# Quantised cross attention in a decoder kernel: three pairs of banks for scores, one for turned weights, one for mixes and half turns, and the loop over head pairs written out

## The chip, the cores and the metric

The kernel runs on one core of a Trainium2 chip. The metric is the device time of one execution in microseconds (us), and lower is better. Engines are TensorE (PE in the profile, PEld for its weight loads), VectorE (DVE), ScalarE (ACT), GpSimd (POOL) and SyncE (SP). They run side by side, each through its own instructions in order, and wait for each other on semaphores.

## The reference, cut to what matters

The program is a decoder of two layers: gated delta rule, rotary cross attention, expert attention, causal attention, quantised cross attention, ternary feed forward. The change is in the fifth part alone, 16 heads of width 16 over 1024 queries and 1024 keys:

```python
q = _fq_sym(q, axis=-1)          # whole numbers from -127 to 127, times a scale
k = _fq_sym(k, axis=-1)
v = _fq_sym(v, axis=2)
attn = jnp.einsum('bhqd,bhkd->bhqk', q, k)
attn = jax.nn.softmax(attn.astype(jnp.float32), axis=-1)
attn = _fq_unsigned(attn, axis=-1)     # round(x / (max / 255)) * (max / 255)
out = jnp.einsum('bhqk,bhkd->bhqd', attn, v)
out = jnp.transpose(out, (0, 2, 1, 3)).reshape(B, N, C)
return out @ Wp + bp
```

## The kernel before, in words

`quantized_cross_attention` works on pairs of heads, `hp` from 0 to 7. A pair has 16 **units**, u from 0 to 15: head `u // 8` of the pair, and batch `u % 8`, which is a block of 128 queries against all 1024 keys. There are 128 units in all; the text counts them through as n = 16 hp + u where that is easier. Each unit goes through seven steps, and the text calls them by these letters:

- **S**, scores, TensorE, line 2716: two matmuls of 128x512 into two banks of PSUM. Before, units use banks 0 and 1 or banks 2 and 3 in turn.
- **M**, maxima, VectorE, line 2934: the largest score of each row.
- **bias**, GpSimd, line 2681: the maxima times the scale of the queries, as a shift for the exponential.
- **E**, exponential, ScalarE, line 2830: all 1024 scores to `e`, with their sum (a second, short record of the same line).
- **R**, rounding, VectorE, line 2939: `e` to whole numbers in `e_big`, bf16.
- **T**, turn of the weights, TensorE, line 2728: eight 128x128 transposes into one bank. Before, banks 4 and 5 in turn.
- **K**, keep, the turned weights from PSUM to `e_t`: on ScalarE (line 2837) in eleven units of a pair, on VectorE (line 2943) in units 1, 4, 7, 10 and 13 (`ON_VECTOR`).

After that TensorE makes the **mix** of the unit (line 2743, eight small matmuls with the values into bank 6 for the first head and bank 7 for the second), and after the eighth mix of a head VectorE copies the bank out (line 2947, the **mix copy**). Once in a pair TensorE turns the queries (before u = 4) and the keys (before u = 6) of the next pair with eight transposes each, through bank 7 (line 2692). ScalarE copies them out whole: the queries with one copy of 1024 columns (line 2820, `keep_q`), the keys with two copies on 64 partitions each (lines 2824 and 2825, `keep_k`).

Every engine's order is written out by hand in its `pair` function. In unit u:

- TensorE: turns if due, S(u+2), T(u), mix(u-1). S(u+2) waits for E(u), which frees its two banks.
- ScalarE: E(u+1), K(u), then `keep_q` in unit 4 and `keep_k` in unit 6.
- VectorE: R(u), M(u+2), K(u) if it is one of the five; the mix copy of the first head at the end of unit 10, that of the second at the end of unit 2 of the next pair.
- GpSimd: the biases, one after another, without a loop.

Pairs 0 and 7 are written out. Pairs 1 to 6 are a loop of three turns (`pairs_of`, `eng.Fori`) on TensorE, ScalarE and VectorE, and the places they read are computed in registers (`bass.ds`).

Of the kernel before, what the change touches and what calls it, by code (L numbers as in the profile page):

```python
# [8 lines left out]
ALU = mybir.AluOpType  # L9
ACT = mybir.ActivationFunctionType  # L10
# [2556 lines left out]
def quantized_cross_attention(core, wq_dram, bq_dram, wp_dram, bp_dram, keys):  # L2567
# [13 lines left out]
    UNITS = 2 * B  # L2581
    psum, bank, xt, ident = core.psum, core.bank, core.xt, core.ident
    with ExitStack() as ctx:
# [20 lines left out]
        top, bias = ([sb(f"{n}{i}", [128, 1]) for i in range(2)] for n in ("top", "bias"))  # L2604
# [8 lines left out]
        qt_made, kt_made, qt_kept, kt_kept = (sem(n) for n in ("qt_made", "kt_made", "qt_kept", "kt_kept"))  # L2613

# [7 lines left out]
        TURN_Q, TURN_K = 4, 6  # L2622
        ON_VECTOR = (1, 4, 7, 10, 13)

        def wait_kept(eng, hp, u):
# [7 lines left out]
        def pairs_of(eng, pair):  # L2633

            pair(0, 0, True, True)
            with eng.Fori(0, PAIRS // 2 - 1) as i:
                pair(2 * i + 1, 1, False, True)
                pair(2 * i + 2, 0, False, True)
            pair(PAIRS - 1, 1, False, False)
# [17 lines left out]
        with nc.Block() as block:  # L2657
# [9 lines left out]
            def _(pool):  # L2667
# [8 lines left out]
                def shift(hp, u):  # L2676

                    p, j = u // B, u % B
                    pool.wait_ge(top_ready, UNITS * hp + (u + 1))
                    at = hp * 2 + p + j * HEADS  # L2680
                    nc.gpsimd.tensor_scalar(bias[u % 2][:], top[u % 2][:], q_neg[:, at:at + 1], LN255,  # L2681
                                            ALU.mult, ALU.add).then_inc(bias_ready, 1)

                for hp in range(PAIRS):
                    for u in range(UNITS):
                        shift(hp, u)

            @block.tensor
            def _(pe):
# [7 lines left out]
                def turn_k(hp):  # L2697
                    pe.wait_ge(qt_kept, hp + 1)
                    turn(k_part, core.bank_bf(7), hp, kt_made)
# [9 lines left out]
                def scores(hp, s, u, first=False):  # L2709
                    p, j = u // B, u % B  # L2710
                    if u == 0:
                        pe.wait_ge(kt_kept, hp + 1)
                    if not first:
                        pe.wait_ge(exp_done, UNITS * hp + u - 1)
                    for half in range(HALVES):
                        mm = nc.tensor.matmul(bank[2 * (u % 2) + half], q_t[s][:, j * S:(j + 1) * S],  # L2716
                                              k_own[s][p][:, half * BANK:(half + 1) * BANK],
                                              start=True, stop=True)
                    mm.then_inc(s_made, 1)

                def turn_probs(hp, u, first=False):
                    pe.wait_ge(round_ready, UNITS * hp + (u + 1))
                    if u > 1:
                        wait_kept(pe, hp, u - 2)
                    elif not first:
                        wait_kept(pe, hp - 1, UNITS + u - 2)
                    for m in range(B):
                        mm = nc.tensor.transpose(core.bank_bf(4 + u % 2)[:, m * 128:(m + 1) * 128],  # L2728
                                                 e_big[u % 2][:, m * 128:(m + 1) * 128], core.ident_bf[:])
                    mm.then_inc(t_made, 1)  # L2730

                def mix(hp, u, first=False, more=True):

                    p, j = u // B, u % B
                    wait_kept(pe, hp, u)
                    if j == 0 and p == 0 and not first:
                        pe.wait_ge(pv_kept, 2 * hp - 1)
                    if j == 0 and p == 1:
                        pe.wait_ge(kt_kept, hp + 2 if more else hp + 1)
                        if not more:  # L2740
                            pe.wait_ge(pv_kept, 2 * hp)
                    for m in range(B):
                        mm = nc.tensor.matmul(bank[6 + p][:, j * D:(j + 1) * D], e_t[u % 2][:, m, :],
                                              v_int[:, m, bass.ds(hp * 2 * D + p * D, D)], start=(m == 0), stop=(m == B - 1))
                    if j == B - 1:
                        mm.then_inc(pv_made, 1)

                def pair(hp, s, first, more):

                    for u in range(UNITS):  # L2750
                        if more and u == TURN_Q:
                            pe.wait_ge(kt_kept, hp + 1)
                            if not first:
                                pe.wait_ge(pv_kept, 2 * hp)
                            turn(q_int, core.bank_bf(7), hp + 1, qt_made)
                        if more and u == TURN_K:
                            turn_k(hp + 1)
                        if u + 2 < UNITS:
                            scores(hp, s, u + 2)
                        elif more:  # L2760
                            scores(hp + 1, 1 - s, u + 2 - UNITS)
                        turn_probs(hp, u, first and u < 2)
                        if u > 0:
                            mix(hp, u - 1, first, more)
                        elif not first:
                            mix(hp - 1, UNITS - 1)
# [23 lines left out]
                scores(0, 0, 0, True)  # L2790
                pe.wait_ge(q_read, 4)
                scores(0, 0, 1, True)
                turn_first(1, qt_made)
                pe.wait_ge(qt_kept, 1)
                pairs_of(pe, pair)
                mix(PAIRS - 1, UNITS - 1)
# [20 lines left out]
            def _(act):  # L2817
                def keep_q(hp, s):
                    act.wait_ge(qt_made, hp + 1)
                    nc.scalar.copy(q_t[s][:], core.bank_bf(7)).then_inc(qt_kept, 1)  # L2820

                def keep_k(hp, s):
                    act.wait_ge(kt_made, hp + 1)
                    nc.scalar.copy(k_own[s][0][0:HW], core.bank_bf(7)[0:HW])
                    nc.scalar.copy(k_own[s][1][HW:2 * HW], core.bank_bf(7)[HW:2 * HW]).then_inc(kt_kept, 1)

                def exps(hp, u):
                    p, j = u // B, u % B
                    act.wait_ge(bias_ready, UNITS * hp + (u + 1))
                    nc.scalar.activation(e[u % 2][:], psum[:, 2 * (u % 2) * BANK:(2 * (u % 2) + 2) * BANK], ACT.Exp,  # L2830
                                         bias=bias[u % 2][:],
                                         scale=q_scale[:, bass.ds(hp * 2 + (p + j * HEADS), 1)],
                                         accum_out=total[:, bass.ds(hp * 2 + (p + j * HEADS), 1)]).then_inc(exp_done, 1)

                def keep_probs(hp, u):
                    act.wait_ge(t_made, UNITS * hp + (u + 1))
                    nc.scalar.copy(e_t[u % 2][:].rearrange("p m n -> p (m n)"), core.bank_bf(4 + u % 2)).then_inc(t_kept, 1)  # L2837

                def pair(hp, s, first, more):
                    for u in range(UNITS):  # L2840
                        if u + 1 < UNITS:
                            exps(hp, u + 1)
                        elif more:
                            exps(hp + 1, 0)
                        if u not in ON_VECTOR:
                            keep_probs(hp, u)
                        if more and u == TURN_Q:
                            keep_q(hp + 1, 1 - s)
                        if more and u == TURN_K:
                            keep_k(hp + 1, 1 - s)  # L2850

# [22 lines left out]
                exps(0, 0)  # L2874
                second_part(1)
                keep_first(1, qt_made, qt_kept)
                pairs_of(act, pair)
# [6 lines left out]
            def _(dve):  # L2884
# [47 lines left out]
                def maxima(hp, u):  # L2932
                    dve.wait_ge(s_made, UNITS * hp + (u + 1))
                    vec.tensor_reduce(top[u % 2][:], psum[:, 2 * (u % 2) * BANK:(2 * (u % 2) + 2) * BANK], AX.X,  # L2934
                                      ALU.max).then_inc(top_ready, 1)

                def rounds(hp, u):
                    dve.wait_ge(exp_done, UNITS * hp + (u + 1))
                    vec.tensor_scalar(e_big[u % 2][:], e[u % 2][:], ROUND, -ROUND, ALU.add, ALU.add).then_inc(round_ready, 1)  # L2939

                def keep_probs(hp, u):
# [397 lines left out]
```

## Time and profile before

| | |
|---|---|
| median of three runs | 1801.89 us (1801.33 to 1802.82) |
| the profiled execution | 1814.06 us, with a span of 1812.3 us from its first to its last instruction |
| mean granted clock of TensorE | 0.890 of full |
| first to last E of the stage | 1414.7 us to 1709.2 us, 128 of them |
| work left when the last E starts | K, mix, mix copy, then output projection, norm, feed forward |

The times in the views are microseconds from the start of the span, except a "mean" of one instruction, which is in nanoseconds. The busy time of an engine is the sum of its records. On VectorE and ScalarE the record of an instruction goes on for about 0.1 us after the next one has begun, so what one instruction takes away from its engine is read from start to start.

### The profile page before, as it was taken

To read this page: it belongs to the slowest core of one execution; us is meant where nothing else is said; L and a number is where in the kernel's file an instruction comes from. 1 tells how busy PE (TensorE), PEld (TensorE's weight loads), DVE (VectorE), ACT (ScalarE), POOL (GpSimd) and SP (SyncE) were. 2 spreads that over 40 slices of the span, in tenths; PEclk is the share of its full clock that TensorE was granted. 3 is DMA by queue.
4 is the path that set the end of the run, shared out by engine and by line. 5 is a ranking of instruction groups with operands and counts; after the bars stand their busy time and mean duration, and the time that the engine had idled before them with its cause. 6 is when DMAs were issued, how large, how long until landed. Compare 5 with 4: busy or idle time off the path is not lost. (4 is left out here: it accounts for less than half of the span.)

```text
span 1812.3 us, 28768 instructions
## 1 busy us (share of the span) xinstructions
PE 1459.7 (81%) x10767; PEld 992.3 (55%) x10823; DVE 1102.7 (61%) x1838; ACT 835.3 (46%) x1703; POOL 513.1 (28%) x720
## 2 busy tenths in 40 slices
PE   6739999999986578979998869999997567676535
PEld 4427777778874233344444657777776344444323
DVE  4778888986425557546523233334335888888866
ACT  3336555664433245531101014434443788988734
POOL 1699999998801610000000000000001111111100
PEclk9869999998778679979999989999998898988867
DMA  3221333213110440033231420001000000000000
GB/s 91 76 50 27 77 83 82 56 34 85 31 36 15 59 64 11 2 113 102 82 101 50 145 81 25 30 23 35 23 26 18 1 2 1 0 0 0 1 0 24
DMA packets 88873, 79.80 MB, mean 44 GB/s; under 512 B 57311, under 2 KB 71775, under 8 KB 88559
## 3 DMA queue, kind: packets, MB, share of 16 engines
q1 hardware_dynamic: 88271, 78.07, 16.7%
q8 instruction: 63, 1.03, 0.2%
q10 hardware_dynamic: 504, 0.41, 0.2%
q14 instruction: 35, 0.29, 0.1%
HBM read 64.43 MB, written 7.47 MB: 40 GB/s over the span
## 5 line engine op out<-in xcount | busy, mean ns | idle before, releaser
L426 POOL TENSOR_TENSOR a_x_blocks<-a_x_blocks,a_xt_blocks 64x31 f32<-64x31 f32 (+15 forms) x248 | 198.1, 799 | 19.4
L421 POOL TENSOR_TENSOR a_xt_blocks<-a_l_blocks,a_x_blocks 64x31 f32<-64x31 f32 (+15 forms) x248 | 176.3, 711 | 64.0 <-DMA a_l_blocks<-delta_blocks 44.1
L2182 PE MATMUL psum<-c_xw,c_w_qkv 128*128 128x512 f32 x384 | 165.3, 593 | 0.0
L2830 ACT ACTIVATE e_e<-psum,e_bias,e_q_scale 128x1024 f32<-128x1024 f32 x128 | 154.6, 1208 | 22.6 <-POOL e_bias L2681 21.3
L2934 DVE TENSOR_REDUCE e_top<-psum 128x1 f32<-128x1024 f32 x128 | 156.2, 1221 | 10.0 <-PE psum L2716 8.7
L2672 POOL MEMSET e_k_own<- 64x1024 bf16 x4 | 3.8, 945 | 554.7 <-POOLq L62 554.5
L2716 PE MATMUL psum<-e_k_own,e_q_t 128*128 128x512 bf16 x215 | 79.1, 439 | 64.2 <-ACT e_e L2830 60.4
L2681 POOL TENSOR_SCALAR e_bias<-e_top,e_q_neg 128x1 f32<-128x1 f32 x128 | 53.2, 415 | 261.7 <-DVE e_top L2934 261.7
L2182 PEld LDWEIGHTS psum<-c_xw,c_w_qkv 128*128 128x128 f32 x384 | 72.8, 190 | 91.2 <-issue 90.9
L2728 PEld LDWEIGHTS psum<-ident_bf,e_e_big 128*128 128x128 bf16 x1024 | 66.6, 106 | 102.3 <-DVE e_e_big L2939 99.7
L2412 PE MATMUL psum<-x_chan,d_w_qkv 128*128 128x512 f32 x256 | 116.3, 598 | 0.0
L2728 PE MATMUL psum<-ident_bf,e_e_big 128*128 128x128 bf16 x1024 | 89.3, 237 | 33.2 <-DVE e_e_big L2939 28.7
L1616 DVE TENSOR_REDUCE b_top<-psum 128x4 f32<-128x1024 f32 x64 | 77.6, 1222 | 50.6 <-PE psum L1388 50.1
L2939 DVE TENSOR_SCALAR e_e_big<-e_e 128x1024 bf16<-128x1024 f32 x128 | 88.2, 689 | 26.4 <-ACT e_e L2830 26.0
L2539 DVE TENSOR_TENSOR d_masked<-psum,causal 128x512 f32<-128x512 f32 x32 | 22.1, 691 | 123.2 <-PE psum L2441 123.2
L2837 ACT COPY e_e_t<-psum 128x1024 bf16<-128x1024 bf16 x88 | 88.7, 1008 | 13.5 <-PE psum L2728 12.4
L1551 ACT ACTIVATE b_probs<-psum 128x1024 f32<-128x1024 f32 x64 | 65.5, 1024 | 61.6 <-PE psum L1415 61.4
L2265 DVE TENSOR_TENSOR c_xw<-x_chan,c_mix 128x1024 f32<-128x1024 f32 x32 | 37.7, 1222 | 91.5 <-DMA c_mix<-expert_weights 80.3
L2510 ACT ACTIVATE d_probs<-d_masked,d_neg_top 128x128 f32<-128x128 f32 x128 | 49.7, 391 | 74.1 <-DVE d_neg_top L2545 74.1
L863 DVE SCALAR_TENSOR_TENSOR a_act_t<-a_pad,a_taps,a_act_t 128x1024 f32<-128x1024 f32 x48 | 74.0, 1541 | 1.7
L452 PE MATMUL psum<-x_chan,a_w_qk 128*128 128x512 f32 x128 | 73.7, 718 | 0.8 <-ACT a_act_t L685 0.8
L2412 PEld LDWEIGHTS psum<-x_chan,d_w_qkv 128*128 128x128 f32 x256 | 46.9, 193 | 47.6 <-issue 47.5
(431 smaller groups left out, 3202.6 us busy)
## 6 DMA issues: line engine op xcount, KB each, us to landing
a_alpha<-delta_alpha SPq DMA_DIRECT2D x16, 512.0 KB, 5.2
c_mix<-expert_weights SPq DMA_DIRECT2D x16, 512.0 KB, 4.1
c_aw<-expert_weights SPq DMA_DIRECT2D x16, 512.0 KB, 3.9
c_w_qkv<-in_expert_qkv SPq DMA_DIRECT2D x16, 384.0 KB, 4.6
d_w_qkv<-in_heads_qkvo SPq DMA_DIRECT2D x16, 384.0 KB, 3.2
b_stack<-b_parts SPq DMA_DIRECT2D x90, 64.0 KB
a_w_qk<-in_delta_heads SPq DMA_DIRECT2D x8, 256.0 KB, 4.3
a_w_v<-in_delta_heads SPq DMA_DIRECT2D x8, 256.0 KB, 5.6
```

Source lines behind the costliest of these rows:

```text
L421: gp.tensor_tensor(outer[here, 0:below, 0:j + 1], l_blocks[here, j, j + 1:].unsqueeze(2).broadcast_to([LANES, below, j + 1]), x_blocks[her ...
L426: gp.tensor_tensor(x_blocks[here, j + 1:, 0:j + 1], x_blocks[here, j + 1:, 0:j + 1], outer[here, 0:below, 0:j + 1], ALU.subtract).then_inc ...
L863: vec.scalar_tensor_tensor(out=act_t[kind][:], in0=src, scalar=w, in1=act_t[kind][:], op0=ALU.mult, op1=ALU.add).then_inc(tapped_v, 1)
L1616: vec.tensor_reduce(top[:, t, :, 2 * g:2 * g + 2], two_banks(slot(k)).rearrange("p (f i m) -> p f i m", f=2, i=2), AX.X, ALU.max).then_inc ...
L2182: mm = nc.tensor.matmul(bank[2 * kind + half][:], w_slot[p][:, kind, ct, :], xw[p][:, ct, cols(half)], start=False, stop=True, skip_group_ ...
L2412: mm = nc.tensor.matmul(dst, w_slot[slot][:, kind, ct, :], xt[:, ct, cols(half)], start=(ct == 0), stop=(ct == CT - 1))
L2716: mm = nc.tensor.matmul(bank[2 * (u % 2) + half], q_t[s][:, j * S:(j + 1) * S], k_own[s][p][:, half * BANK:(half + 1) * BANK], start=True, ...
L2728: mm = nc.tensor.transpose(core.bank_bf(4 + u % 2)[:, m * 128:(m + 1) * 128], e_big[u % 2][:, m * 128:(m + 1) * 128], core.ident_bf[:])
L2830: nc.scalar.activation(e[u % 2][:], psum[:, 2 * (u % 2) * BANK:(2 * (u % 2) + 2) * BANK], ACT.Exp, bias=bias[u % 2][:], scale=q_scale[:, b ...
L2837: nc.scalar.copy(e_t[u % 2][:].rearrange("p m n -> p (m n)"), core.bank_bf(4 + u % 2)).then_inc(t_kept, 1)
L2934: vec.tensor_reduce(top[u % 2][:], psum[:, 2 * (u % 2) * BANK:(2 * (u % 2) + 2) * BANK], AX.X, ALU.max).then_inc(top_ready, 1)
L2939: vec.tensor_scalar(e_big[u % 2][:], e[u % 2][:], ROUND, -ROUND, ALU.add, ALU.add).then_inc(round_ready, 1)
```

## The change

Scores get three slots (banks 0 and 1, 2 and 3, 4 and 5) by n % 3. All turned weights go through bank 6 (`TURNED`). Bank 7 (`MIXED`) takes the mixes of both heads in its first half, and in its second half four transposes at a time of the next pair's queries or keys: the turns are cut into halves, made at the end of units 2 and 4 (queries) and 10 and 12 (keys), and copied out by `keep_half` on ScalarE one unit later. The four engines' `pair` functions become `unit(n)`, and all 128 units are written out, with fixed places instead of registers.

The new order in unit n:

- TensorE: S(n+3), T(n), mix(n-1), half turn if due.
- ScalarE: E(n+1), K(n-1), half copy if due.
- VectorE: the mix copy first, if due (units 1 and 9), M(n+2), R(n), K(n-1) if it is one of the five.

The core of the diff:

```diff
-                def scores(hp, s, u, first=False):
-                    if not first:
-                        pe.wait_ge(exp_done, UNITS * hp + u - 1)
+                def scores(n):
+                    hp, p, j = who(n)
+                    if n == 0:
+                        pe.wait_ge(kt_kept, 1)
+                    elif n % UNITS == 0:
+                        pe.wait_ge(half_kept, len(TURNS) * hp)
+                    if n >= RING:
+                        pe.wait_ge(exp_done, n - RING + 1)
...
+                def turn_probs(n):
+                    pe.wait_ge(round_ready, n + 1)
+                    if n > 0:
+                        wait_kept(pe, n - 1)
                     for m in range(B):
-                        mm = nc.tensor.transpose(core.bank_bf(4 + u % 2)[:, m * 128:(m + 1) * 128],
+                        mm = nc.tensor.transpose(core.bank_bf(TURNED)[:, m * 128:(m + 1) * 128],
...
+                def mix(n):
+                    hp, p, j = who(n)
+                    wait_kept(pe, n)
+                    if j == 0 and n > 0:
+                        pe.wait_ge(pv_kept, 2 * hp + p)
+                    if halves_before(n + 1) > 0:
+                        pe.wait_ge(half_kept, halves_before(n + 1))
...
+                def unit(n):
+                    hp, u = divmod(n, UNITS)
+                    if n + RING < ALL:
+                        scores(n + RING)
+                    turn_probs(n)
+                    if n > 0:
+                        mix(n - 1)
+                    if hp + 1 < PAIRS and u in TURNS:
+                        at = TURNS.index(u)
+                        turn_half(q_int if at < 2 else k_part, hp + 1, at % 2)
...
+                def keep_half(hp, at):
+
+                    act.wait_ge(half_made, len(TURNS) * hp + at + 1)
+                    s, own = (hp + 1) % 2, slice(at % 2 * BANK, (at % 2 + 1) * BANK)
+                    if at < 2:
+                        nc.scalar.copy(q_t[s][:, own], half_turned()).then_inc(half_kept, 1)
+                    else:
+                        nc.scalar.copy(k_own[s][0][0:HW, own], half_turned()[0:HW])
+                        nc.scalar.copy(k_own[s][1][HW:2 * HW, own], half_turned()[HW:2 * HW]).then_inc(half_kept, 1)
...
+                def unit(n):
+                    hp, u = divmod(n, UNITS)
+                    if n + 1 < ALL:
+                        exps(n + 1)
+                    if n > 0 and (n - 1) % UNITS not in ON_VECTOR:
+                        keep_probs(n - 1)
+                    if hp + 1 < PAIRS and u - 1 in TURNS:
+                        keep_half(hp, TURNS.index(u - 1))
...
-                        rounds(hp, u)
-                        if u + 2 < UNITS:
-                            maxima(hp, u + 2)
-                        elif more:
-                            maxima(hp + 1, u + 2 - UNITS)
-                        if u in ON_VECTOR:
-                            keep_probs(hp, u)
-                        if u == B + 2:
-                            keep_mix(hp, 0)
-                        if u == 2 and not first:
-                            keep_mix(hp - 1, 1)
+                def unit(n):
+                    hp, u = divmod(n, UNITS)
+                    if u == B + 1:
+                        keep_mix(hp, 0)
+                    if u == 1 and hp > 0:
+                        keep_mix(hp - 1, 1)
+                    if n + 2 < ALL:
+                        maxima(n + 2)
+                    rounds(n)
+                    if n > 0 and (n - 1) % UNITS in ON_VECTOR:
+                        keep_probs(n - 1)
```

## Rows read from the trace of the kernel before

**Rows 1.** The exponential's line alone: count, ns min/median/max, first and last start.

```profile
L2830 ACT ACTIVATE e_e<-psum,e_bias,e_q_scale x128: 1193/1204/1232, 1414.7 to 1709.2; 128x1024 f32<-128x1024 f32 x128
```

**Rows 2.** Window of one head pair: length, busy by engine (PE, PEld, DVE, ACT, POOL), clock.

```profile
1508.34:1545.64 37.30, 25.28 (x301) 16.31 (x305) 32.56 (x40) 33.20 (x47) 6.33 (x16) 0.91 0.00 1
```

**Rows 3.** Waits of the stage: who waited for whom, us in total, times, longest.

```profile
ACT e_e L2830 <- POOL e_bias L2681: 21.3, 52, 4.6
```

**Rows 4.** Groups of instructions in the window of Rows 2: VectorE's K.

```profile
L2943 DVE COPY e_e_t<-psum 128x1024 bf16<-128x1024 bf16 x5 | 3.4, 680 | 0.0
```

**Rows 5.** Order of time in pair 0, written out: start, us, engine, line.

```profile
1424.31 1.22 DVE L2934 TENSOR_REDUCE e_top<-psum 128x1 f32<-128x1024 f32 x1
...
1424.45 0.62 PE L2728 MATMUL psum<-ident_bf,e_e_big 128*128 128x128 bf16 x8 [0.26 <-DVE e_e_big L2939]
...
1425.11 1.01 ACT L2837 COPY e_e_t<-psum 128x1024 bf16<-128x1024 bf16 x1 [0.22 <-PE psum L2728]
...
1425.44 0.68 DVE L2939 TENSOR_SCALAR e_e_big<-e_e 128x1024 bf16<-128x1024 f32 x1
1425.62 0.64 POOL L2681 TENSOR_SCALAR e_bias<-e_top,e_q_neg 128x1 f32<-128x1 f32 x1 [2.06 <-DVE e_top L2934]
1426.04 1.22 DVE L2934 TENSOR_REDUCE e_top<-psum 128x1 f32<-128x1024 f32 x1
...
1426.18 0.62 PE L2728 MATMUL psum<-ident_bf,e_e_big 128*128 128x128 bf16 x8 [0.48 <-DVE e_e_big L2939]
1426.29 1.21 ACT L2830 ACTIVATE e_e<-psum,e_bias,e_q_scale 128x1024 f32<-128x1024 f32 x1 [0.17 <-POOL e_bias L2681]
...
1426.64 0.35 PE L2743 MATMUL psum<-e_v_int,e_e_t 128*128 128x16 bf16 x8
...
1426.84 0.61 PE L2692 MATMUL psum<-ident_bf,e_q_int 128*128 128x128 bf16 x8
1427.35 0.27 POOL L2681 TENSOR_SCALAR e_bias<-e_top,e_q_neg 128x1 f32<-128x1 f32 x1 [1.10 <-DVE e_top L2934]
...
1427.48 1.00 ACT L2837 COPY e_e_t<-psum 128x1024 bf16<-128x1024 bf16 x1
1427.62 0.69 DVE L2939 TENSOR_SCALAR e_e_big<-e_e 128x1024 bf16<-128x1024 f32 x1 [0.36 <-ACT e_e L2830]
...
1427.64 0.61 PE L2716 MATMUL psum<-e_k_own,e_q_t 128*128 128x512 bf16 x2 [0.19 <-ACT e_e L2830]
1428.28 1.22 DVE L2934 TENSOR_REDUCE e_top<-psum 128x1 f32<-128x1024 f32 x1
...
1428.38 1.22 ACT L2830 ACTIVATE e_e<-psum,e_bias,e_q_scale 128x1024 f32<-128x1024 f32 x1
```

**Rows 6.** The same view, start of the stage: a copy of half the queries, then E(1).

```profile
1418.52 0.58 ACT L2867 COPY e_q_t<-psum 128x512 bf16<-128x512 bf16 x1 [0.72 <-PE psum L2782]
1419.00 1.21 ACT L2830 ACTIVATE e_e<-psum,e_bias,e_q_scale 128x1024 f32<-128x1024 f32 x1
```

**Rows 7.** The same view, ScalarE alone: a key copy on 64 partitions, then E.

```profile
1509.36 1.01 ACT L2825 COPY e_k_own<-psum 64x1024 bf16<-64x1024 bf16 x1
1510.39 1.21 ACT L2830 ACTIVATE e_e<-psum,e_bias,e_q_scale 128x1024 f32<-128x1024 f32 x1
```

**Rows 8.** The same view, end of the stage: last K, last mix, last mix copy.

```profile
1711.92 1.01 ACT L2837 COPY e_e_t<-psum 128x1024 bf16<-128x1024 bf16 x1 [0.21 <-PE psum L2728]
...
1712.98 0.38 PE L2743 MATMUL psum<-e_v_int,e_e_t 128*128 128x16 bf16 x8 [0.85 <-ACT e_e_t L2837]
1713.40 0.29 DVE L2947 COPY e_att<-psum 128x128 f32<-128x128 f32 x1 [2.20 <-PE psum L2743]
```

**Rows 9.** Windows of 4 us, TensorE alone: busy us, instructions, granted clock.

```profile
1546.00:1550.00 4.00, 0.99 (x16) 0.76 0.00 0
1550.00:1554.00 4.00, 3.84 (x37) 0.50 0.00 0
```

**Rows 10.** Order of time, TensorE alone: the first scores after a pair's key copies.

```profile
1549.44 0.63 PE L2716 MATMUL psum<-e_k_own,e_q_t 128*128 128x512 bf16 x1 [3.01 <-ACT e_e L2830]
```

More of the change, by code:

```diff
@@ L2603, in quantized_cross_attention @@
         e_t = [sb(f"e_t{i}", [128, B, 128], BF16) for i in range(2)]
-        top, bias = ([sb(f"{n}{i}", [128, 1]) for i in range(2)] for n in ("top", "bias"))
+        top, bias = ([sb(f"{n}{i}", [128, 1]) for i in range(RING)] for n in ("top", "bias"))
         total, inv = sb("total", [128, B * HEADS]), sb("inv", [128, B * HEADS])
@@ L2631, in wait_kept, with who, score_banks, row_of @@
                 eng.wait_ge(t_kept, (UNITS - len(ON_VECTOR)) * hp + (u - before + 1))
[L2633 to L2639, printed above, removed]
+        def who(n):
+            return n // UNITS, n % UNITS // B, n % B
+        def score_banks(n):
+            return psum[:, 2 * (n % RING) * BANK:(2 * (n % RING) + 2) * BANK]
+        def row_of(n):
+            hp, p, j = who(n)
+            return hp * 2 + p + j * HEADS
+        def half_turned():
+            return core.bank_bf(MIXED)[:, BANK:2 * BANK]
+        def halves_before(n):
+            hp, u = divmod(n, UNITS)
+            if hp >= PAIRS - 1:
+                return len(TURNS) * (PAIRS - 1)
+            return len(TURNS) * hp + sum(t < u for t in TURNS)
         def groups(t):
@@ L2727, in turn_probs @@
                     for m in range(B):
-                        mm = nc.tensor.transpose(core.bank_bf(4 + u % 2)[:, m * 128:(m + 1) * 128],
-                                                 e_big[u % 2][:, m * 128:(m + 1) * 128], core.ident_bf[:])
+                        mm = nc.tensor.transpose(core.bank_bf(TURNED)[:, m * 128:(m + 1) * 128],
+                                                 e_big[n % 2][:, m * 128:(m + 1) * 128], core.ident_bf[:])
                     mm.then_inc(t_made, 1)
[L2732 to L2741, printed above, removed]
+                def mix(n):
+                    hp, p, j = who(n)
+                    wait_kept(pe, n)
[3 more added lines that the diff above has]
+                        pe.wait_ge(half_kept, halves_before(n + 1))
@@ L2789, in _ @@
                 pe.wait_ge(q_read, 2)
-                scores(0, 0, 0, True)
+                scores(0)
                 pe.wait_ge(q_read, 4)
-                scores(0, 0, 1, True)
+                for n in range(1, RING):
+                    scores(n)
                 turn_first(1, qt_made)
                 pe.wait_ge(qt_kept, 1)
-                pairs_of(pe, pair)
-                mix(PAIRS - 1, UNITS - 1)
+                for n in range(ALL):
+                    unit(n)
+                mix(ALL - 1)
                 for half in range(HALVES):
@@ L2817, in _ @@
             def _(act):
[L2818 to L2833, printed above, removed]
@@ L2873, in _ @@
                 keep_first(0, q0_made, q0_kept)
-                exps(0, 0)
+                exps(0)
                 second_part(1)
                 keep_first(1, qt_made, qt_kept)
-                pairs_of(act, pair)
+                for n in range(ALL):
+                    unit(n)
+                keep_probs(ALL - 1)
                 for half in range(HALVES):
@@ L2966, in _ @@
-                maxima(0, 1)
+                maxima(0)
+                maxima(1)
                 units_q(1)
-                pairs_of(dve, pair)
+                for n in range(ALL):
+                    unit(n)
                 keep_mix(PAIRS - 1, 1)
```

125 lines of the change are left out of this document (51 added, 74 removed).

## The prediction

> **What bounds the kernel now.** I read the exponential's line first: 128 of them between 1414.7 and 1709.2 us [rows 1], so the stage runs at 2.3 us a unit, and the change touches nothing outside. The window of one pair [rows 2] then shows 37.30 us with VectorE at 32.56 and ScalarE at 33.20 us busy and TensorE at 25.28: two engines near nine tenths, neither full, so order and waits set the pace. The list of waits says which: ScalarE waits for the bias, 21.3 us in 52 places [rows 3]. The order of time [rows 5] shows the ring behind it. E(u) frees the banks for S(u+2), then follow M, bias and E(u+2), two units later.
>
> From the same rows I take distances **from start to start**, in code without a loop, with TensorE at full clock [rows 5]:
>
> - On ScalarE: E to next 1.20, K to next 0.89.
> - On VectorE: M to next 1.14, R to next 0.60. A K on VectorE lasts 0.68 [rows 4], to next 0.60 by the same overlap; a mix copy lasts 0.29 [rows 8], to next 0.20.
> - E to its R 1.33 and to the S it frees 1.36; S to M 0.64; R to T 0.74; T to K 0.66; T to the mix behind it 0.46; mix to what follows 0.20.
> - M to E with an R right behind M: 1.98.
> - K on ScalarE to the TensorE work that waits for it 1.06, mix to mix copy 0.42 [rows 8]; for a K on VectorE 0.73, its 0.68 and 0.05 for the signal.
>
> **What each part costs.**
>
> *ScalarE's own work.* Per pair before: 16 x 1.20 + 11 x 0.89 + 0.89 (queries) + 2 x 1.02 (keys, [rows 7]) = 31.9. After: a half copy of queries costs 0.48 [rows 6]; a half copy of keys on 64 partitions lasts 0.58 like that one, and since such copies do not overlap the next instruction [rows 7], two are 1.19. Bounds for the two: 2 x 0.48, if they overlap after all, and 2 x 1.02, the whole copies; 1.19 is nearest to the half row. Sum 19.2 + 9.8 + 0.96 + 2.38 = 32.3, 0.4 more. VectorE's own work stays at 16 x 1.74 + 5 x 0.60 + 2 x 0.20 = 31.2. So the pair can come down to 32.3 at best, and what decides is how many waits are left.
>
> *Third slot.* It gives S(n+3) a unit of lead, so the ring above has about 2 us of slack. That would remove the 21.3 us [rows 3], if nothing else made M late.
>
> *Mix copies.* They now stand at the head of VectorE's queue in units 1 and 9, ahead of M and R. The copy in unit 1 needs mix(15) of the pair before, which TensorE issues behind T(16), which with one bank needs K(15) out first. Queued behind it: M(3), R(1), and through them T(1) and E(3). The copy in unit 9 needs mix(7), behind T(8), which needs K(7) on VectorE.
>
> *Half turns in the mixes' bank.* A mix waits until the half turned before it is copied out, and S(16), the first scores of the next pair, waits for the last key half: H3, on ScalarE in unit 13 behind E(14) and K(12). Before, the keys were copied in unit 6, eight units ahead of need. Queued behind S(16) on TensorE: T(13), mix(12), S(17); on VectorE M(16), R(14), K(13), M(17).
>
> *The path through one pair*, each start from the distances above, from E(1) = 0 (the other operands of each step I worked out too; they come earlier):
>
> - K(15) 1.20, T(16) 2.25, mix(15) 2.71, mix copy 3.13. VectorE had been free since 1.50: **1.6 us idle**. M(3) 3.32, R(1) 4.46, M(4) 5.06, E(4) 7.04, where ScalarE alone would be at 5.38.
> - K(2) 8.24, first half of the queries 9.13, E(5) 9.61, K(3) 10.81, T(4) 11.86, mix(3) 12.32, second half turned 12.52, S(8) 12.75, M(8) 13.39.
> - VectorE in a row: M(9) 15.13, M(10) 16.98, R(8) 18.12, K(7) 18.72. T(8) 19.45, mix(7) 19.91, mix copy 20.33, **1.0 us idle** before it, M(11) 20.52, E(11) 22.50.
> - K(9) 23.70, T(10) 24.75, keys' first half turned from 25.41, copied 25.84 to 27.03, E(13) 27.03, K(11) 28.23, E(14) 29.12, K(12) 30.32, H3 31.21.
> - **S(16) 32.45**, when H3 is through (1.19 and 0.05). TensorE has had nothing since 30.4, VectorE nothing since 29.8. M(16) 33.09, R(14) 34.23, K(13) 34.83, M(17) 35.43, E(17) **37.41**.
>
> So a pair takes 37.4 us against 37.30 [rows 2]: of the 5.1 us over ScalarE's own 32.3, 3.3 come from the two mix copies and 1.8 from S(16). The waits for biases go, and waits for mixes and the key half stand in their place.
>
> *The loop.* Distances inside the loop are up to 0.1 us longer behind a bias; that gain is in the 1.98 already. No step of the path waits for a branch. Written out, TensorE's stream is longer to fetch; pair 0 is written out already and its order of time has no gap for it [rows 5], so I put nothing, and at most 1 us.
>
> *First and last pair, and the end.* Pair 0 has no mix copy in unit 1, so it is 2.1 us shorter: 35.3. Pair 7 has no halves and no S(16): E(1) to E(15) is 30.1 by the same walk. Then the one bank costs at the end: T(14) waits for K(13), T(15) for K(14), and K(15) starts 3.9 us after the last E, where it was 1711.92 - 1709.18 = 2.7 [rows 8]. From E(1) to the last K: 35.3 + 6 x 37.4 + 30.1 + 3.9 = 293.8, against 1711.92 - 1419.00 = 292.9 [rows 6, 8]: **+0.9 us**.
>
> *TensorE's clock.* Before, TensorE idles 3.01 us behind the key copies [rows 10], and its clock is at the lower of the two levels right after, 0.50 for 4 us [rows 9]; so this is in the 37.30. In the new order the idle time before S(16) is 2.0 us, with 1.1 to 1.7 us more in units 0 to 2 behind the mix copy. An idle time of 2 us is not in the trace; 3.01 is nearer to it than the 0.2 to 0.5 us between full-clock rows [rows 5], so I take the lower level there. At that level eight transposes take about 0.4 us more, and so do two scores: M(16) 0.4 later, K(14) and T(15) with it, 0.6 a pair in all, over seven pairs 4.2. Bounds: 0, if the clock holds, and 1.9 a pair if it is low in units 1 to 4 as well (S(3), mix(15) and S(8) each 0.4 later).
>
> Sum: 0.9 + 4.2 = **+5.1 us**. On the profiled execution, 1814.06, this gives 1819.2; on the median of the runs, 12 us lower because it was taken without a profile, **1807.0**.
>
> *The bias behind an R.* With R right behind M the bias takes 0.64 us, without it 0.27 [rows 5]. The new order puts an R behind nearly every M: E(4), E(11) and E(17) each come 0.37 later than without it, 1.1 us a pair, which the 1.98 contains; at 0.27 the sum would be 1.1 x 7 = 8 us lower. The Trainium skill (SBUF — State Buffer, section "SBUF: two separate sides") says that VectorE in its two-port mode and GpSimd hold a shared pair of ports for a whole instruction while the other is blocked, which speaks against this order; the trace agrees, with 0.64 against 0.27.
>
> **The rivals.**
>
> 1. *Clock holds.* The same path with TensorE at full clock: +0.9, 1802.8. For it: only 2.0 us of idle time, not 3.01. Against it: units 0 to 2 are thin as well.
> 2. *Faster: the mixes are in time.* If VectorE's mix copies don't wait, E(4) comes 1.7 us and E(11) 1.4 us sooner and a pair falls to 34.3: 6 x 3.1 + 1.4 + 2 = 22 us, 1780. This needs mix(15) 1.6 us and mix(7) 1.0 us earlier than I have them. For it: before, the copies never waited except at the very end [rows 8], and two engines have 5 us of idle time in 37 [rows 2]. Against it: before, they stood a unit later and at the end of the unit. The Trainium skill (PSUM — Partial Sum Buffer, section "Engine vs sequencer instructions") says that VectorE's queue is strict first in, first out; by that rule nothing passes a waiting copy, which is the forecast's side.
> 3. *Slower: the thin stretch keeps the clock low.* The 1.9 a pair above: 0.9 + 13.3 = 14, 1816. It decides once TensorE's clock is low when mix(15) is made.
> 4. *The bank that mixes and halves share.* If mixes wait longer for halves than I have it (whole copies' 2 x 1.02 for the keys), a pair costs 2 x 0.85 = 1.7 more: 1818.
>
> **How the numbers follow.** A measurement of this kernel tells a change from none at about 0.2%, 3.6 us. Forecast (pair 37.7 to 38.4) 0.40, its own range 1804 to 1811; clock holds 0.26; faster 0.18; slow clock 0.11; longer halves 0.05. Of the forecast a quarter lies under 1805.5. Slower: 0.30 + 0.11 + 0.05 = 0.46. Same: 0.10 + 0.26 = 0.36. Faster: 0.18. Range: from 1793, which takes in the third of the faster case where the copies wait less but still wait, to 1816; 0.12 is left below and 0.06 above.
>
> **What would show it.** Mix copies (line 2947) with 1.0 to 1.6 us of idle time before them, released by the mix; scores of the next pair's first unit released by ScalarE's key halves, with 2 us of TensorE idle; waits of E for the bias far under 21.3 us; 37.4 to 38.4 us from a pair's first key half to the next pair's; half copies of 0.58. It is wrong if the idle time before mix copies is missing and pairs take under 36 us, or if the clock is full behind S(16).

## The result and the profile after

| | before | after |
|---|---|---|
| median of the timed runs | 1801.61 us (1799.68 to 1802.82, four) | 1824.40 us (1822.93 to 1825.65, four) |
| ratio | | **1.0127**, 95% interval 1.011 to 1.0145 |
| profiled execution, span | 1812.3 us | 1822.1 us |
| first to last E (start to start) | 294.5 us | 311.1 us |
| last E to the end of the span | 103.1 us | 105.9 us |

Slower, as forecast, but 22.8 us instead of 5, outside the range. The spans differ by less than the runs because the first profile of before had a late start of the stage; `before_again` below shows that. The stage and what follows it give 16.6 + 2.8 = 19.4 us of the 22.8; the last 3 us are within what two executions of one kernel differ by outside the stage (the first E of the changed kernel at 1405.1 and, in a second profile on another chip, at 1410.5 us).

The lines of the changed kernel that answer to [rows 1] and [rows 3]: the exponential, the copy of the key halves, the mix copy (each with the idle time before it). Columns as in [rows 1]; under each, what its engine waited for in us and times.

```profile
L2845 ACT ACTIVATE e_e<-psum,e_bias,e_q_scale x128: 1204/1207/1242, 1405.1 to 1716.2; 128x1024 f32<-128x1024 f32 x128
...
  POOL e_bias L2700: 40.3, 32
...
L2838 ACT COPY e_k_own<-psum x14: 581/581/582, 1434.8 to 1678.2; 64x512 bf16<-64x512 bf16 x14
...
L2960 DVE COPY e_att<-psum x16: 291/292/293, 1428.0 to 1722.9; 128x128 f32<-128x128 f32 x16
...
  PE psum L2761: 23.5, 16
```

E waits for the bias for 40.3 us in 32 places where it was 21.3 in 52 [rows 3]: rarer and longer, because M itself is late behind a mix copy or a key half. So the sign that the prediction named, waits for the bias "far under 21.3 us", did not come: in its own path E(4) comes at 7.04 where ScalarE alone would be at 5.38, and ScalarE's share of such a delay is a wait for the bias. Every mix copy waits, 23.5 us in 16 places; before, only the last one did [rows 8].

One head pair of the changed kernel, from key half to key half, answers to [rows 2]:

```profile
1434.76:1474.36 39.60, 25.10 (x299) 16.42 (x305) 31.93 (x39) 33.46 (x49) 10.20 (x16) 0.80 0.01 2
```

39.60 us for the same work, against 37.30. Over six pairs the mean is (1678.2 - 5.4 - 1434.8) / 6 = 39.67 us; 5.4 is the step from the third half to the fourth. TensorE's clock is 0.80 of full here, against 0.91.

The order of time at the border of two pairs (pair 0 to pair 1), then the second head's mix copy of a later pair:

```profile
1438.36 0.38 PE L2717 MATMUL psum<-ident_bf,e_k_part 128*128 128x128 bf16 x4
...
1440.15 0.58 ACT L2838 COPY e_k_own<-psum 64x512 bf16<-64x512 bf16 x1
1440.75 1.21 ACT L2845 ACTIVATE e_e<-psum,e_bias,e_q_scale 128x1024 f32<-128x1024 f32 x1
1440.78 1.03 PE L2739 MATMUL psum<-e_k_own,e_q_t 128*128 128x512 bf16 x2 [2.04 <-ACT e_k_own L2838]
1441.61 1.06 PE L2749 MATMUL psum<-ident_bf,e_e_big 128*128 128x128 bf16 x8
1441.85 1.22 DVE L2946 TENSOR_REDUCE e_top<-psum 128x1 f32<-128x1024 f32 x1 [3.27 <-PE psum L2739]
...
1443.84 1.20 ACT L2845 ACTIVATE e_e<-psum,e_bias,e_q_scale 128x1024 f32<-128x1024 f32 x1 [1.79 <-POOL e_bias L2700]
...
1489.38 0.29 DVE L2960 COPY e_att<-psum 128x128 f32<-128x128 f32 x1 [1.30 <-PE psum L2761]
```

TensorE is idle for 2.04 us until the key half is out (2.0 forecast), VectorE for 3.27 us until the scores are there (32.45 - 29.8 and the 0.64 behind it, 3.3), then ScalarE for 1.79 us. S takes 1.03 us and T 1.06: the lower level of the clock, where full speed gives 0.61 and 0.62 [rows 5]. TensorE alone in windows of 4 us, through the start of a pair (columns as in [rows 9]):

```profile
1474.00:1478.00 4.00, 3.20 (x26) 0.50 0.00 0
1478.00:1482.00 4.00, 2.47 (x25) 0.50 0.00 0
1482.00:1486.00 4.00, 3.08 (x31) 0.50 0.02 4
1486.00:1490.00 4.00, 3.11 (x36) 0.80 0.00 0
1490.00:1494.00 4.00, 2.23 (x20) 0.62 0.00 0
1494.00:1498.00 4.00, 3.77 (x39) 0.52 0.00 0
```

From 1474 to 1498 us the clock is at the lower level most of the time. Before, one such window follows the key copies of a pair [rows 9].

### The profile page after: what moved, and what is told of

The parts are those of the page before. It is cut to its first block and busy times, and to the rows that moved or that the text cites. A ratio compares the mean times of both kernels' runs of the same rounds, so it can differ in the third digit from the quotient of the medians.

```text
span 1822.1 us, 28631 instructions
## 1 busy us (share of the span) xinstructions
PE 1455.0 (80%) x10766; PEld 995.7 (55%) x10823; DVE 1099.8 (60%) x1838; ACT 837.4 (46%) x1724; POOL 542.4 (30%) x720
## 5 line engine op out<-in xcount | busy, mean ns | idle before, releaser
L426 POOL TENSOR_TENSOR a_x_blocks<-a_x_blocks,a_xt_blocks 64x31 f32<-64x31 f32 (+15 forms) x248 | 198.1, 799 | 19.4
L2946 DVE TENSOR_REDUCE e_top<-psum 128x1 f32<-128x1024 f32 x128 | 156.0, 1220 | 37.7 <-PE psum L2739 36.9
L2845 ACT ACTIVATE e_e<-psum,e_bias,e_q_scale 128x1024 f32<-128x1024 f32 x128 | 155.1, 1212 | 42.3 <-POOL e_bias L2700 40.3
L2749 PE MATMUL psum<-ident_bf,e_e_big 128*128 128x128 bf16 x1024 | 101.5, 258 | 89.4 <-ACT e_e_t L2850 43.6
L2749 PEld LDWEIGHTS psum<-ident_bf,e_e_big 128*128 128x128 bf16 x1024 | 79.3, 117 | 163.1 <-DVE e_e_big L2952 144.3
L2700 POOL TENSOR_SCALAR e_bias<-e_top,e_q_neg 128x1 f32<-128x1 f32 x128 | 81.7, 638 | 250.0 <-DVE e_top L2946 244.4
L2739 PE MATMUL psum<-e_k_own,e_q_t 128*128 128x512 bf16 x214 | 86.4, 478 | 20.9 <-ACT e_k_own L2838 13.9
```

The costliest lines, as they stand in the source:

```text
L426: gp.tensor_tensor(x_blocks[here, j + 1:, 0:j + 1], x_blocks[here, j + 1:, 0:j + 1], outer[here, 0:below, 0:j + 1], ALU.subtract).then_inc ...
L2700: nc.gpsimd.tensor_scalar(bias[n % RING][:], top[n % RING][:], q_neg[:, at:at + 1], LN255, ALU.mult, ALU.add).then_inc(bias_ready, 1)
L2739: mm = nc.tensor.matmul(bank[2 * (n % RING) + half], q_t[hp % 2][:, j * S:(j + 1) * S], k_own[hp % 2][p][:, half * BANK:(half + 1) * BANK] ...
L2749: mm = nc.tensor.transpose(core.bank_bf(TURNED)[:, m * 128:(m + 1) * 128], e_big[n % 2][:, m * 128:(m + 1) * 128], core.ident_bf[:])
L2845: nc.scalar.activation(e[n % 2][:], score_banks(n), ACT.Exp, bias=bias[n % RING][:], scale=q_scale[:, at:at + 1], accum_out=total[:, at:at ...
L2946: vec.tensor_reduce(top[n % RING][:], score_banks(n), AX.X, ALU.max).then_inc(top_ready, 1)
```

## The experiments

"E to E" is the distance from the first to the last start of E in the run's profile, and needs no comparison of chips. Ratios are to the kernel before, measured in the same rounds on the same chip; its median there was 1805.0 us for `before_again`, `mix_copy_late`, `turns_early` and `late_and_early`, 1804.3 for `clock_filled`, `before_unrolled`, `two_slots` and `late_early_filled`, and 1806.7 for the other four. "The fast order" is that of `late_and_early`. Where a pair has a length, it is one of pairs 1 to 6; the changed kernel's is 39.67 us by its key halves and 39.65 us from E(1) to E(17).

| run | E to E, us | ratio to before (95%) |
|---|---|---|
| before, first profile / again | 294.5 / 294.2 | 1 |
| changed, first / again | 311.1 / 311.1 | 1.0127 / 1.0128 (1.0111 to 1.0145) |
| `late_in_unit_1` | 298.9 | 1.0032 (1.0013 to 1.0051) |
| `late_in_unit_9` | 295.5 | 1.0008 (0.9990 to 1.0025) |
| `mix_copy_late` | 285.7 | 0.9955 (0.9929 to 0.9981) |
| `turns_early` | 296.5 | 1.0055 (1.0031 to 1.0079) |
| `late_and_early` | 271.0 | **0.9878** (0.9833 to 0.9924) |
| `clock_filled` | 302.9 | 1.0056 (1.0034 to 1.0078) |
| `late_early_filled` | 273.3 | 0.9881 (0.9850 to 0.9911) |
| `six_on_vector` | 270.5 | 0.9863 (0.9834 to 0.9891) |
| `before_unrolled` | 290.3 | 0.9965 (0.9946 to 0.9984) |
| `two_slots` | 548.3 | 1.1394 (1.1353 to 1.1436) |

**before_again.** No edit.

> The kernel before, unchanged, for a second profile: its first profiled execution took 1814.06 us where its timed runs take 1801.6, and the change cost 22.8 us by the timed runs but 9.8 us between the two spans. If the extra 12 us of that first profile lay ahead of the stage (a slower load or a slower earlier stage), this execution has its first exponential near 1403 to 1406 us instead of 1414.7 and 294.5 us from first to last exponential as before. If the stage itself varies from execution to execution, that distance differs by more than 2 us.

```profile
L2830 ACT ACTIVATE e_e<-psum,e_bias,e_q_scale x128: 1194/1205/1234, 1406.7 to 1700.9; 128x1024 f32<-128x1024 f32 x128
```

The stage is as long as in [rows 1] (294.2 us) and starts 8.0 us earlier, 1406.7 against 1414.7 (1403 to 1406 expected). Of the 9.7 us between the two spans (1802.6 and 1812.3), 8.0 lie ahead of the stage. So the first profile's own time was no fair base for the change; the stage's length was. The prediction put the 12 us down to the profile; this execution was profiled too, and took 1804.36 us.

**changed_again.** No edit.

> The changed kernel as it is, on the same chip and in the same rounds as the next three. All theories: 1.0 to 1.5% slower than before, and 309 to 313 us from first to last exponential as in its first profile. If another chip gave another time, the comparison with its variants would have to be made here.

1829.34 us, ratio 1.0128, E to E 311.1 us: both the loss and the length of the stage repeat.

**mix_copy_late.**

```diff
                     hp, u = divmod(n, UNITS)
-                    if u == B + 1:
-                        keep_mix(hp, 0)
-                    if u == 1 and hp > 0:
-                        keep_mix(hp - 1, 1)
                     if n + 2 < ALL:
                         maxima(n + 2)
                     rounds(n)
                     if n > 0 and (n - 1) % UNITS in ON_VECTOR:
                         keep_probs(n - 1)
+                    if u == B + 1:
+                        keep_mix(hp, 0)
+                    if u == 1 and hp > 0:
+                        keep_mix(hp - 1, 1)
```

> Changed kernel with the two mix copies moved from the head to the end of VectorE's units 1 and 9. Theory A (the forecast's path: VectorE idles behind the mix copies, and the thin stretch then keeps TensorE's clock low): 3.3 us a pair less on the path and 1 us less from the clock, seven pairs: 1824.4 - 30 = 1794, at most 1800. Theory B (the single bank of turned weights sets the pace, the copies only fill time that is idle anyway): within 4 us of 1824.

```profile
L2960 DVE COPY e_att<-psum x16: 279/282/290, 1428.5 to 1696.9; 128x128 f32<-128x128 f32 x16
its engine sat idle before it (us, times) until:
  PE psum L2761: 4.2, 1
```

1795.18 us. Four lines in another place take 25.4 us out of the stage, and the slower kernel becomes faster than the one before. The waits for mixes are gone but for the last, and none of their size came in their stead: theory A. A pair takes 36.3 us on average from E(1) to E(17), where the changed kernel takes 39.65.

**late_in_unit_1 and late_in_unit_9.** The same edit for the second head's copy alone (`u == 1`), and for the first head's alone (`u == B + 1`).

> Changed kernel with only the second head's mix copy moved, from the head to the end of unit 1. Theory A (the two copies are separate losses, 1.8 and 1.4 us of the path, with the clock behind the first): 14 of the 25 us that both gave, E to E 297. If the loss in one place only moves to the other, under 6 us.

> Changed kernel with only the first head's mix copy moved, from the head to the end of unit 9. Theory A: 8 to 11 of the 25 us, E to E 300 to 303; the two single moves add up to the double one. If not additive, the sum of the two differs from 25 by over 6 us.

12.2 and 15.6 us, together 27.8 against 25.4 for both at once. They are two losses and add up. The shares came out the other way round, and unit 9 gave more than the 8 to 11 us expected: the path had 1.8 us for unit 1 and 1.4 for unit 9. One part of it is plain: unit 9 has a mix copy in eight pairs, unit 1 in seven. The other is TensorE's clock. From E(11) to E(13), TensorE alone, first the changed kernel, then `late_in_unit_9`, both in pair 3:

```profile
1548.39:1553.62 5.23, 4.41 (x46) 0.56 0.00 0
```

```profile
1540.02:1544.62 4.60, 2.97 (x45) 1.00 0.00 0
```

The walk has 4.53 us for this stretch. The changed kernel takes 5.05 to 5.23 in each of its seven pairs with a pair behind it, at a clock of 0.50 to 0.69, and `late_in_unit_1` 5.03 to 5.23; `late_in_unit_9` takes 4.60 or 4.61 in all seven, at 1.00, and so does `clock_filled` below, where the copy still waits. So the wait for the first head's mix also costs 0.6 us a pair by the clock behind it, about 4 of the 15.6 us, and for that the prediction had nothing.

**turns_early.**

```diff
-        TURNS = (2, 4, 10, 12)
+        TURNS = (2, 4, 6, 7)
```

> Changed kernel with the four half turns after units 2, 4, 6 and 7 instead of 2, 4, 10 and 12, so that the last key half is out long before the next pair's first scores ask for it. Theory A: 1.8 us a pair less on the path and 0.6 to 1 us from the clock, seven pairs: 1824.4 - 18 = 1806. Theory B: a late key half is hidden by ScalarE's own backlog, within 4 us of 1824. Moving the halves together puts more on ScalarE in units 3 to 8, which the 2.0 us it has spare there should take.

```profile
DVE e_att L2960 <- PE psum L2761: 27.4, 15, 2.2
ACT e_e L2845 <- POOL e_bias L2700: 20.6, 31, 1.4
...
DVE e_top L2946 <- PE psum L2739: 13.1, 26, 1.3
```

14.6 us out of the stage, where 18 were expected. This is the list of waits (total, times, longest) of 1410 to 1700 us: M now waits for scores at most 1.3 us, where it was 3.7, and the waits for mixes are all still there, and longer: 27.4 us, where the changed kernel has 18.3 in the same window. The copy in unit 9 waits up to 2.2 us, where it was 0.98 us: two half turns now stand near mix(7) on TensorE, which may be why the gain is under 18; no run takes that apart. The late key half was not hidden.

**late_and_early.** Both edits.

> Both edits: mix copies at the end of their units, half turns after units 2, 4, 6 and 7. Theory A: what is left of a pair is ScalarE's own 32.3 us and 1 to 2 us of short waits, 34 us against 39.7 now: 1824.4 - 40 = 1784, and faster than the kernel before by 1%. Theory B: no better than 1815. If only one of the two matters, the time equals that run's.

```profile
1460.00:1494.10 34.10, 21.95 (x306) 14.18 (x304) 31.79 (x40) 33.00 (x50) 10.19 (x16) 0.95 0.01 1
```

A pair takes (1632.8 - 2.4 - 1425.6) / 6 = 34.1 us, as expected, with ScalarE at 33.0 us busy. E to E falls by 40.1 us, and 25.4 + 14.6 is 40.0: the two losses add up. 1780.39 us, 1.2% faster than the kernel before.

**clock_filled.**

```diff
+        FILL = {0: 6, 3: 2, 4: 4, 5: 2, 12: 3, 13: 2}
...
-                    elif n % UNITS == 0:
-                        pe.wait_ge(half_kept, len(TURNS) * hp)
                     if n >= RING:
                         pe.wait_ge(exp_done, n - RING + 1)
+                        for _ in range(FILL.get(n % UNITS, 0)):
+                            nc.tensor.matmul(bank[2 * (n % RING)], core.zero_bf[:, 0:S], core.zero_bf[:],
+                                             start=True, stop=True)
+                    if n > 0 and n % UNITS == 0:
+                        pe.wait_ge(half_kept, len(TURNS) * hp)
```

> Changed kernel with extra matmuls of zeros, 128x512 in bf16, into the score banks right before the scores overwrite them: six ahead of each pair's first scores (in the wait for the key half), and two, four, two, three and two ahead of those of units 3, 4, 5, 12 and 13; the results do not change. Theory A1 (beyond the path of 37.4 us, the 39.7 us of a pair are TensorE's clock at the lower level): the mean granted clock of the stage rises from 0.77 to over 0.9 and a pair falls to 37.4 to 38.2, so 1824.4 - 13 = 1811. Theory A2 (the clock is low but costs nothing, the excess is in my distances): clock up, time within 4 us of 1824 or longer by the extra matmuls. E to E of the stage 311 us now: 299 under A1.

TensorE alone over 240 us of the stage, first the changed kernel, then this one:

```profile
1425.00:1665.00 240.00, 157.87 (x1810) 0.77 0.01 1
```

```profile
1425.00:1665.00 240.00, 160.92 (x1998) 0.96 0.01 1
```

More work on TensorE, and a shorter stage, though not by as much as expected (302.9 us, not 299). The clock rises from 0.77 to 0.96, E to E falls by 8.2 us, and a pair by 1.35, from 39.67 to (1674.7 - 5.4 - 1439.4) / 6 = 38.32. Pair 0 is 1.9 us longer than in the changed kernel, 38.80 against 36.93. The waits for mixes stay. In two of the pairs the clock is at 1.00; this is the window of one, pair 3, from E(1) to E(17), TensorE alone:

```profile
1527.01:1564.81 37.80, 24.59 (x317) 1.00 0.01 2
```

The same pair on ScalarE, E(1), E(5), E(11), E(13) and E(17):

```profile
1527.01 1.21 ACT L2849 ACTIVATE e_e<-psum,e_bias,e_q_scale 128x1024 f32<-128x1024 f32 x1
...
1536.71 1.22 ACT L2849 ACTIVATE e_e<-psum,e_bias,e_q_scale 128x1024 f32<-128x1024 f32 x1
...
1549.83 1.20 ACT L2849 ACTIVATE e_e<-psum,e_bias,e_q_scale 128x1024 f32<-128x1024 f32 x1 [1.36 <-POOL e_bias L2701]
...
1554.44 1.20 ACT L2849 ACTIVATE e_e<-psum,e_bias,e_q_scale 128x1024 f32<-128x1024 f32 x1
...
1564.81 1.21 ACT L2849 ACTIVATE e_e<-psum,e_bias,e_q_scale 128x1024 f32<-128x1024 f32 x1
```

| distance, us | the prediction's walk | this pair, clock 1.00 | changed kernel, mean of six pairs |
|---|---|---|---|
| E(1) to E(5) | 9.61 | 9.70 | 10.28 |
| E(5) to E(11) | 12.89 | 13.12 | 13.30 |
| E(11) to E(13) | 4.53 | 4.61 | 5.19 |
| E(13) to E(17) | 10.38 | 10.37 | 10.88 |
| E(1) to E(17) | 37.41 | 37.80 | 39.65 |

The changed kernel's order takes 37.80 us at full clock, with the extra matmuls in it. So the lower level costs a pair at least 39.65 - 37.80 = 1.85 us, where the forecast's term was 0.6.

**late_early_filled.** The fast order with `FILL = {u: 1 for u in range(16)}`.

> The fast order with one extra 128x512 matmul of zeros ahead of every unit's scores, into banks that the scores overwrite. If TensorE's clock still costs time in the fast order (its profile has slices at 0.7 and 0.9), 2 to 5 us faster than 1780.4; if ScalarE alone sets the pace, the same; if TensorE has too little spare time for 0.22 us more a unit, slower.

The clock is at 0.99, and nothing is gained: E to E 273.3 against 271.0, with nearly all of the 2.3 us in pairs 0 and 1; pairs 2 to 6 take 34.17 us, as before (34.1). The fast order had its clock at 0.96 already, so this is a small test: what is left of the lower level there costs nothing that can be seen.

**before_unrolled.** In the kernel before:

```diff
-            pair(0, 0, True, True)
-            with eng.Fori(0, PAIRS // 2 - 1) as i:
-                pair(2 * i + 1, 1, False, True)
-                pair(2 * i + 2, 0, False, True)
-            pair(PAIRS - 1, 1, False, False)
+            for hp in range(PAIRS):
+                pair(hp, hp % 2, hp == 0, hp + 1 < PAIRS)
```

> The kernel before with its loop over pairs written out and nothing else changed. If the loop costs what the forecast read, up to 0.1 us at each exponential behind a bias in pairs 1 to 6, the stage is 3 to 7 us shorter than 294.3 us; 1797 to 1802. If a longer instruction stream cost fetch time, it would be slower than before by 5 us or more.

```profile
L2827 ACT ACTIVATE e_e<-psum,e_bias,e_q_scale x128: 1194/1205/1235, 1402.0 to 1692.3; 128x1024 f32<-128x1024 f32 x128
```

E to E 290.3, 4 us less, ratio 0.9965. Pairs 1 to 6, which were in the loop, fall from 37.3 to 36.4 us each. Pair 0, written out in both, is 1.4 us longer than before, with TensorE's clock at 0.53 from E(3) to E(5) where it was 1.00; what lowers it there is open. The loop did cost what its distances said, and the longer instruction stream costs nothing to be seen in pairs 1 to 6. So the rest of the change, without this part, is a loss of about 21 us in the stage.

**two_slots.** The fast order with `RING = 2`.

> The fast order (mix copies at the end of units 1 and 9, half turns after units 2, 4, 6 and 7) with two slots for scores instead of three and nothing else changed: what the third slot is worth once nothing else holds VectorE up. Theory A: maxima of unit n+2, at the head of VectorE's unit n, then wait for E(n), S and 0.64 us, with R(n) behind them, so a unit takes about E 1.33 + S 0.64 + M 1.14 + R 0.60 over what it overlaps: a pair over 38 us against 34, 1780 + 35 = 1815. Theory B (the gain is all from the two edits): within 5 us of 1780.

```profile
1600.74 0.63 PE L2739 MATMUL psum<-e_k_own,e_q_t 128*128 128x512 bf16 x1 [0.23 <-ACT e_e L2845]
1601.41 1.22 DVE L2946 TENSOR_REDUCE e_top<-psum 128x1 f32<-128x1024 f32 x1 [2.20 <-PE psum L2739]
1602.55 0.68 DVE L2952 TENSOR_SCALAR e_e_big<-e_e 128x1024 bf16<-128x1024 f32 x1
...
1603.29 1.03 PE L2749 MATMUL psum<-ident_bf,e_e_big 128*128 128x128 bf16 x8 [1.92 <-DVE e_e_big L2952]
...
1604.12 0.41 PE L2761 MATMUL psum<-e_v_int,e_e_t 128*128 128x16 bf16 x8
1604.38 1.01 PE L2739 MATMUL psum<-e_k_own,e_q_t 128*128 128x512 bf16 x2
1605.43 1.23 DVE L2946 TENSOR_REDUCE e_top<-psum 128x1 f32<-128x1024 f32 x1 [2.20 <-PE psum L2739]
```

Eight times the loss that was expected, 277 us of the stage. The rows show a chain that the expectation did not close: M stands ahead of R, so R waits for the scores; T waits for R; and the next S stands behind T and the mix. S, M, R, T, mix, S is one ring in every unit. Its parts, at the lower level of the clock, are 1605.43 - 1604.38 = 1.05 from S to M, then 1.14, 0.74, 0.83 and 0.26, together 1605.43 - 1601.41 = 4.0 us from M to M. (The first S above shows one of its two matmuls; the other record is missing from the trace.) The mean over the stage is 4.3 us a unit. TensorE's clock is at 0.50 in 1425 to 1665 us, where the fast order has 0.96. By the distances at full clock the same ring is 0.64 + 1.14 + 0.74 + 0.46 + 0.20 = 3.2 us, so about 1 us of a unit comes with the clock; this is an estimate. The order with M first needs the third slot. Whether the third slot gains anything without that order was not run.

**six_on_vector.** The fast order with one more K on VectorE, and three of the units that it takes moved:

```diff
-        ON_VECTOR = (1, 4, 7, 10, 13)
+        ON_VECTOR = (1, 4, 7, 9, 12, 14)
```

> The fast order (mix copies at the end of their units, half turns after units 2, 4, 6 and 7) with six kept units on VectorE (1, 4, 7, 9, 12, 14) instead of five. Own work of a pair then is 31.4 us on ScalarE and 31.8 on VectorE, against 32.3 and 31.2. If the fast order's 34.1 us a pair is ScalarE's own work and short waits, this is 0.3 to 0.9 us a pair faster, 1775 to 1778; if VectorE is already as much the limit, the same or slower.

270.5 us, ratio 0.9863 (0.9834 to 0.9891), against 271.0 and 0.9878 (0.9833 to 0.9924). Not to be told apart, where 0.3 to 0.9 us a pair were expected if ScalarE alone were the limit. Moving one K takes load from ScalarE and gains nothing that can be measured; that VectorE is by then as much the limit would explain it, and was not tested.

## Why the prediction was right in direction and wrong in size

- **The bound.** ScalarE and VectorE near nine tenths, waits and order between them: right. `late_and_early` brings a pair to 34.1 us with the same instructions.
- **Distances and path.** Right within 0.4 us a pair where the clock is as the walk assumed: 37.80 us in the pair of `clock_filled` at full clock, 37.41 by the walk. In pair 0, for which the prediction took off 2.1 us, E(5) comes 7.57 us after E(1) and E(11) 20.69 (9.61 and 22.50 less 2.1, 7.5 and 20.4, by the walk). Then the clock falls, and E(13) comes at 25.92 where 24.9 was due:

```profile
1409.45 1.21 ACT L2845 ACTIVATE e_e<-psum,e_bias,e_q_scale 128x1024 f32<-128x1024 f32 x1
...
1417.02 1.22 ACT L2845 ACTIVATE e_e<-psum,e_bias,e_q_scale 128x1024 f32<-128x1024 f32 x1
...
1430.14 1.21 ACT L2845 ACTIVATE e_e<-psum,e_bias,e_q_scale 128x1024 f32<-128x1024 f32 x1 [1.36 <-POOL e_bias L2700]
...
1435.37 1.20 ACT L2845 ACTIVATE e_e<-psum,e_bias,e_q_scale 128x1024 f32<-128x1024 f32 x1
```

```profile
1426.00:1430.00 4.00, 1.79 (x26) 0.94 0.00 0
1430.00:1434.00 4.00, 3.62 (x39) 0.50 0.00 0
```

```profile
1430.03 1.03 PE L2749 MATMUL psum<-ident_bf,e_e_big 128*128 128x128 bf16 x8 [1.67 <-DVE e_e_big L2952]
```

  The first fence is the order of time, ScalarE alone, the second TensorE's windows, the third T(9) in TensorE's order of time, all of the changed kernel. T(9) stands behind the mix copy of unit 9 by way of M(11) and R(9): TensorE is idle for 1.67 us and comes back at the lower level. The idle times that the prediction named are there in their places and sizes: 1.30 to 2.02 us ahead of the mix copy of unit 1, 1.6 on average (1.6 forecast), 0.97 or 0.98 ahead of that of unit 9 (1.0), 2.04 and 3.27 us at S(16) (2.0 and 3.3).
- **What the waits cost.** The path had 3.3 us a pair for the mix copies and 1.8 for S(16). Taking them away gave 25.4 and 14.6 us of stage, 3.6 and 2.1 a pair over seven pairs, each with its share of the clock. Right in the sum; of the two mix copies the first head's was put too low, as its clock was left out.
- **The clock: the step that failed.** "0.6 a pair in all, over seven pairs 4.2" was charged for S(16) alone. The pair is 39.65 us, 2.2 over the 37.4 of the full-clock path. At least 1.85 of that is the clock, and up to 0.4 are the walk's own distances (table in `clock_filled`). By stretches the clock costs 0.5 from E(13) to E(17), where the 0.6 was charged, and three other parts had nothing in the sum: 0.6 from E(1) to E(5), 0.2 from E(5) to E(11), and 0.6 from E(11) to E(13), behind the wait for the first head's mix. This was nearly rival 3, up to 1.9 a pair, put at 0.11. It had units 1 to 4 and S(16), but not the stretch from E(11) to E(13), so that its 1.9 comes near 1.85 is partly luck. The text names idle times of TensorE of 1.1 to 1.7 us in units 0 to 2 and then does not charge them; the 1.67 us ahead of T(9) it does not name. The nearest-row choice took one idle time at a time and not the stretch.
- **The two ends.** From E(1) to the last E the walk gives 289.8 us, the trace 1716.2 - 1409.45 = 306.8. Six pairs are 13.6 us of the 17, pair 0 is 1.6 of it (E(17) at 36.9, not 35.3), the last pair the rest. The mix copy that ends the stage comes 6.7 us after the last E, where it was 4.2 [rows 1, 8]: 2.5 us, with 1.2 forecast.
- **Rival 1** (clock holds) is refuted by 0.77. **Rival 2** (mixes in time) is refuted as a forecast, since every copy waits. `mix_copy_late`, where they are in time, takes 36.3 us a pair and 1795 us, not 34.3 and 1780: its difference of 3.1 us a pair was about right (39.65 to 36.3), but the clock stays low behind the key half (0.58 from E(15) to E(17)). **Rival 4** (longer halves) is refuted: 0.58 us each, 0.59 to 0.61 from start to start.
- **The bias behind an R.** The bias is at 0.64 us behind almost every M. No run takes it apart; in the fast order E waits 5.6 us for the bias in all, so there it is covered.
- **The queue rule.** By the Trainium skill (PSUM — Partial Sum Buffer, section "Engine vs sequencer instructions") VectorE's queue is strict first in, first out. The trace agrees: nothing passed a waiting copy, and moving the copies behind M and R, 1.7 us down their own queue, took 25.4 us out of the stage.

## What to carry to other kernels

A third buffer gives only as much lead as the instruction at the head of each queue leaves it: put what comes from the end of another engine's chain (a mix copy) behind what feeds the next one (M and R), and make what the next stage needs first (the key half) long before. Add up idle times of TensorE over a stretch, not one by one, when you price its clock; here the lower level cost a pair at least 1.85 us, as much as the wait at S(16) cost on the path (1.8). A change that is slower as a whole can hold the best version: here the same slots, banks and straight code, with five lines in other places, go from 1.3% slower to 1.2% faster.

## What the runs showed of the hardware that was not expected

TensorE's clock stays at 0.50 through three windows in a row in which TensorE is busy for 2.5 to 3.2 of 4 us, and is 0.96 over the stage, not 0.77, once extra matmuls of zeros fill some of the gaps. The extra work made the stage 8.2 us shorter. It can be low without an idle time like the 3.01 us of [rows 10]: from E(11) to E(13) the changed kernel has 0.50 to 0.69, behind an idle time of 1.67 us ahead of T(9), and `late_in_unit_9`, where the mix copy does not wait, has 1.00. A copy of 64 partitions by 512 on ScalarE keeps its engine for its whole 0.58 us (the next starts after 0.59 to 0.61), where one of 128 partitions gives it free after 0.48 ([rows 6], and 0.47 to 0.50 for the query halves of the changed kernel).
